# Cosine attention and routing in two token halves, the second behind the first half's dispatch

### What does this kernel compute?

```python
# layer 0, cosine attention: 8 heads of width 8
xn = (x - mean) * rsqrt(var + 1e-5) * ln_w + ln_b
q, k, v = split(xn @ w_qkv)                       # [n, 3 * 64]
q, k = l2norm(q), l2norm(k)                       # per head
attn = softmax(where(causal, 8.0 * q @ k.T, min)) # per sequence and head
x = x + (attn @ v) @ w_out
# layer 1, 160 experts, 8 for each token, over the normalised x
probs = sigmoid(x @ router_w.T + expert_bias)
top_w, top_idx = top_k(probs, 8)                  # normalised, times 2.5
h1 = silu(x @ w_gate[e])                          # only for tokens that chose e
routed = sum over the 8 of  top_w * (h1 @ w_down[e])
shared = silu(x @ w_gate_shared.T) @ w_down_shared.T
x = x + routed + shared
```

### What does the change do?

Layer 0 and the routing are put into one loop over the two halves on every engine: attention of steps 0 to 3, routing and slots of half 0, attention of steps 4 to 7, routing and slots of half 1. The barrier between the layers goes. POOL has only its zeroing left in the attention: ACT takes the square root of the variance and DVE inverts it, and DVE copies the values. The loops of the attention become straight code. The clearing of `slot_rows` for half 0 is moved ahead of the reordering of the weights, and the tiles are laid out anew, so that attention of half 1 may run while half 0 is dispatched.

```diff
+        def cos_vector(dve, layer, begin, end):
...
+            def padded(s):
+                dve.wait_ge(a_qkv.sem, a_qkv.at(0, s))
+                dve.wait_ge(a_av.sem, a_av.before(0, s - 1))
+                for n in range(4):
+                    dve.tensor_copy(VP[:, s % 2, :, n:8:4, DH * n:DH * n + DH],
+                                    QKV[:, :, 128:192].rearrange("p t (h d) -> p t h d", d=DH)[:, :, n:8:4, :]).then_inc(a_vp.sem, 1)
+            def step(i):
+                left = end - 1 - i
                 if left >= 1:
                     normal(i + 1)
+                if left >= 2:
+                    scale(i + 2)
+                if i > begin:
                     add(i - 1)
                 if left >= 3:
-                    front(i + 3)
+                    stats_of(i + 3)
                 if left >= 1:
-                    keys(i + 1, 1 - u)
+                    keys(i + 1, (i + 1) % 2)
                 if left >= 2:
                     squares(i + 2)
                 divide(i)
+                if left >= 2:
+                    padded(i + 2)
...
+        def cos_scalar(act, layer, begin, end):
+            def spread(s):
+                deviations(act, s, layer, first_eps[:, 0:1], EPS)
...
                 if left >= 2:
                     roots(i + 2)
+                if left >= 3:
+                    spread(i + 3)
...
         def middle_vector(dve):
             dve.memset(C9[:], 0.0)
             dve.memset(S8[:], 0.0)
-            own_tiles(dve)
             for h in range(HALVES):
+                cos_vector(dve, 0, HSTEPS * h, HSTEPS * h + HSTEPS)
+                if h == 0:
+                    own_tiles(dve)
+                dve.wait_ge(loaded_all, 16 * (len(weights) - FIRST_WEIGHTS))
                 route_half(dve, 0, h, nothing)
                 slots(dve, 0, h)
...
         def middle_scalar(act):
             for h in range(HALVES):
+                cos_scalar(act, 0, HSTEPS * h, HSTEPS * h + HSTEPS)
                 route_scalar(act, 0, h)
...
         def middle_gpsimd(pool):
-            pool.wait_ge(cleared, 16 * HALVES)
             for run in range(2):
                 for h in range(HALVES):
+                    pool.wait_ge(cleared[h], 16)
                     dispatch(pool, run, h)
...
         def middle_tensor(pe):
...
             for h in range(HALVES):
+                cos_tensor(pe, 0, HSTEPS * h, HSTEPS * h + HSTEPS)
+                pe.wait_ge(loaded_all, 16 * (len(weights) - FIRST_WEIGHTS))
                 route_tensor(pe, 0, h, nothing)
...
 # SP
+            clear(0)
             sp.dma_start(block_of[:, 0:INTER], whole[:, 0:INTER]).then_inc(blocked, 16)
...
+            clear(1)
+            sp.wait_ge(blocked, 16 * 11)
```

More of the change, by code:

```diff
@@ L82, in program @@
         both_eps = sb("both_eps", [P, 1])
+        first_eps = sb("first_eps", [P, 1])
+        CONSTANTS = 15
         ones = sb("ones", [P, P])
@@ L87, in program @@
         GATHER_AT = ARENA - TPI * 8 * D
-        GLRU_AT = 17808
+        GLRU_AT = 10320
         arena = sb("arena", [P, ARENA])
@@ L191, in program @@
         HML = view([P, 64, 3, DH], BF16)
-        Qs = view([P, 32, HROWS], BF16)
-        Ks = view([P, 32, HROWS], BF16)
         QT = view([P, 2, 2, 4, SEQ], BF16)
         KT = view([P, 2, 2, 4, SEQ], BF16)
-        VP = view([P, 2, TPI, 8, 32])
         PR = view([P, 2, 4, 384])
@@ L199, in program @@
         OT = view([P, SEQ])
+        assert used[0] <= GLRU_AT + 7 * W
+        used[0] = GATHER_AT
+        Qs = view([P, 32, HROWS], BF16)
+        Ks = view([P, 32, HROWS], BF16)
+        VP = view([P, 2, TPI, 8, 32])
         a_link = signal("a_link", 6)
@@ L219, in program, with stats_of, scale @@
         a_x = signal("a_x")
-        def cos_vector(dve, layer):
-            def front(s):
+        def cos_vector(dve, layer, begin, end):
+            def stats_of(s):
                 front_stats(dve, s, layer)
+            def scale(s):
+                invert(dve, s, layer)
                 front_scale(dve, s, layer)
@@ L268, in add @@
                 dve.wait_ge(a_y.sem, a_y.at(0, i))
-                xs = X[:, bass.ds(i * TPI, TPI), :].rearrange("p t d -> p (t d)")
+                xs = X[:, i * TPI:i * TPI + TPI, :].rearrange("p t d -> p (t d)")
                 dve.tensor_tensor(xs, psum[:, 0, :], xs, ALU.add).then_inc(a_x.sem, 1)
-            def step(i, u, first=False, left=STEPS):
+            def padded(s):
[6 more added lines that the diff above has]
+                left = end - 1 - i
                 if left >= 1:
                     normal(i + 1)
-                if not first:
+                if left >= 2:
+                    scale(i + 2)
+                if i > begin:
                     add(i - 1)
                 if left >= 3:
-                    front(i + 3)
+                    stats_of(i + 3)
                 if left >= 1:
-                    keys(i + 1, 1 - u)
+                    keys(i + 1, (i + 1) % 2)
                 if left >= 2:
@@ L284, in step @@
                 divide(i)
[L286 to L301, removed]
+                if left >= 2:
+                    padded(i + 2)
+            dve.wait_ge(constants, CONSTANTS + 3)
+            stats_of(begin)
+            scale(begin)
+            stats_of(begin + 1)
+            squares(begin)
+            padded(begin)
+            normal(begin)
+            scale(begin + 1)
+            stats_of(begin + 2)
+            keys(begin, begin % 2)
+            squares(begin + 1)
+            padded(begin + 1)
+            for i in range(begin, end):
+                step(i)
+            add(end - 1)
+            dve.wait_ge(a_x.sem, a_x.at(0, end - 1))
         def psum_b16(bank):
@@ L315, in split3 @@
             dve.tensor_tensor(parts[:, :, 2, :], rest, parts[:, :, 1, :], ALU.subtract).then_inc(done.sem, 1)
-        def cos_scalar(act, layer):
+        def cos_scalar(act, layer, begin, end):
+            def spread(s):
+                deviations(act, s, layer, first_eps[:, 0:1], EPS)
             def tokens(s):
@@ L349, in weigh, with step @@
                 act.activation(PR[:, n % 2], psum[:, 4:8, 0:384], ACT.Exp, scale=8.0).then_inc(a_exp.sem, 1)
-            def step(i, u, left=STEPS):
+            def step(i):
+                left = end - 1 - i
                 weigh(i, 0)
@@ L362, in step @@
                 if left >= 1:
-                    queries(i + 1, 1 - u)
+                    queries(i + 1, (i + 1) % 2)
                 if left >= 2:
                     roots(i + 2)
[L367 to L379, removed]
+                if left >= 3:
+                    spread(i + 3)
+            act.wait_ge(constants, CONSTANTS + 3)
+            spread(begin)
+            tokens(begin)
+            projected(begin)
+            roots(begin)
+            spread(begin + 1)
+            rows(begin)
+            queries(begin, begin % 2)
+            tokens(begin + 1)
+            projected(begin + 1)
+            roots(begin + 1)
+            spread(begin + 2)
+            for i in range(begin, end):
+                step(i)
         def cos_gpsimd(pool, layer):
@@ L384, in cos_gpsimd @@
             pool.memset(Ks, 0.0).then_inc(constants, 1)
[L385 to L410, removed]
         def rows_of(x, u, k):
@@ L453, in weigh_values, with cos_tensor @@
             return mm
-        def cos_tensor(pe, layer):
-            pe.wait_ge(constants, 17)
+        def cos_tensor(pe, layer, begin, end):
+            pe.wait_ge(constants, CONSTANTS + 3)
             def project(s):
@@ L508, in output, with step @@
                 mm.then_inc(a_y.sem, 1)
-            def step(i, u, first=False, left=STEPS):
+            def step(i):
+                u, left = i % 2, end - 1 - i
                 scores(i, u, 0)
                 scores(i, u, 1)
-                if not first:
+                if i > begin:
                     output(i - 1)
@@ L529, in step @@
                 values(i, u, 3)
[L531 to L546, removed]
+            front_tensor(pe, begin, layer)
+            project(begin)
+            pe.wait_ge(a_qkv.sem, a_qkv.at(0, begin))
+            transposes(begin)
+            front_tensor(pe, begin + 1, layer)
+            pe.wait_ge(a_qt.sem, a_qt.at(0, begin))
+            pe.wait_ge(a_kt.sem, a_kt.at(0, begin))
+            project(begin + 1)
+            for i in range(begin, end):
+                step(i)
+            output(end - 1)
         def earlier(layer):
@@ L1535, in program @@
         INCL = view([P, NE])
-        OWN_END = view([P, NE])
-        OWN = view([P, NE])
         DELTA = view([P, NE])
@@ L1541, in program @@
         JUNK2 = view([P, GROUP, NE], BF16)
-        XNH = view([P, TILES, D])
         EXT = view([P, W])
@@ L1546, in program @@
         RSTD = view([P, HTILES])
-        EWB = view([P, UNROLL, GROUP, EW])
         assert used[0] == GLRU_AT
@@ L1552, in program @@
         assert used[0] >= GLRU_AT + 7 * W
+        EWB = view([P, UNROLL, GROUP, EW])
```

(40 more changed lines are left out.)

### Where does the old version spend its time?

The page is one execution under the profiler, slowest core; times in us unless marked ns, Lnnn a source line. Parts: engine busy times, 40 slices in busy tenths (PEclk is TensorE's granted clock), DMA queues, the critical chain, the costliest instruction groups (busy, mean ns, idle before and its releaser), DMA issues.

```text
span 2560.6 us, 40203 instructions
## 1 busy us (share of the span) xinstructions
PE 1609.0 (63%) x13780; PEld 1072.6 (42%) x13780; DVE 1390.8 (54%) x3629; ACT 972.8 (38%) x1740; POOL 1079.4 (42%) x1177
## 2 busy tenths in 40 slices
PE   3775250688876553454788886521415678888884
PEld 2554140465654242233565664210314334545443
DVE  3556881423555677667532555552317666766646
ACT  2662010344434321220344433367763234444434
POOL 2000477775775773774775775572003000000001
PEclk8997565789987655655899987655758678998998
DMA  7995111799996111111899995110000000000001
GB/s 228 235 386 220 47 51 51 243 374 373 355 350 235 52 52 49 49 51 46 281 385 336 378 350 183 39 52 19 0 0 1 0 1 1 2 1 2 2 2 33
DMA packets 276790, 352.93 MB, mean 138 GB/s; under 512 B 68624, under 2 KB 161104, under 8 KB 276432
## 3 DMA queue, kind: packets, MB, share of 16 engines
q10 hardware_dynamic: 83984, 153.13, 16.6%
q1 hardware_dynamic: 159840, 130.08, 16.4%
q0 software_dynamic: 32768, 67.17, 8.0%
HBM read 201.35 MB, written 167.51 MB: 144 GB/s over the span
## 4 chain that ended last, share of the span: by engine, by line
PE 32%; DVE 21%; POOL 14%; ACT 13%; issue 11%; DMA 7%; SPq 1%; DVEq 0%; ACTq 0%; POOLq 0%
POOL arena L1819 8%; ACT arena L980 6%; POOL slot_rows L1808 5%; PE psum L448 4%; DMA arena<-expert_blocks 3%; PE psum L2039 3%; PE psum L1379 2%; DMA arena<-slot_results,SLOTS 2%; PE psum L2029 2%; PE psum L1990 2%; PE psum L1360 2%; PE psum L1006 2%; PE psum L432 2%; DVE X L1789 2%; DVE XN L590 1%
## 5 line engine op out<-in xcount | busy, mean ns | idle before, releaser
L1808 POOL DMA_INDIRECT slot_rows<-arena,SLOTS x512 | 514.4, 1005 | 328.3 <-issue 328.3
L1819 POOL DMA_INDIRECT arena<-slot_results,SLOTS x512 | 490.4, 958 | 242.8 <-issue 149.3
L1778 DVE COPY arena<-psum 128x512 f32<-128x512 f32 x288 | 195.5, 689 | 384.5 <-PE psum L2039 264.6
L1862 ACT ACTIVATE arena<-psum 128x512 f32<-128x512 f32 x288 | 172.0, 597 | 494.4 <-PE psum L1990 374.9
L169 POOL TENSOR_SCALAR rstd<-mv 128x4 f32<-128x4 f32 x32 | 6.8, 212 | 691.5 <-DVE mv L577 691.2
L1990 PE MATMUL psum<-ident,arena 128*128 128x128 f32 x1152 | 208.1, 309 | 90.8 <-DMA arena<-slot_rows 89.6
L2039 PE MATMUL psum<-arena 64*128 64x128 f32 x2304 | 224.2, 317 | 54.5 <-DVE arena L1778 54.1
L2029 PE MATMUL psum<-arena 128*64 128x128 f32 x2304 | 206.1, 304 | 31.9 <-DMA arena<-expert_blocks 31.7
L1789 DVE SCALAR_TENSOR_TENSOR X<-arena,WEIGHTS,X 128x128 f32<-128x128 f32 x512 | 180.0, 353 | 68.0 <-DMA arena<-slot_results,SLOTS 51.9
L2039 PEld LDWEIGHTS psum<-arena 64*128 64x128 f32 x2304 | 166.6, 203 | 109.3 <-issue 108.3
L1990 PEld LDWEIGHTS psum<-ident,arena 128*128 128x128 f32 x1152 | 134.2, 153 | 134.5 <-issue 70.1
(11 more groups left out here) (249 smaller groups left out, 3074.4 us busy)
## 6 DMA issues: line engine op xcount, KB each, us to landing
arena<-slot_rows ACTq DMA_DIRECT2D x288, 256.0 KB
slot_results<-arena ACTq DMA_DIRECT2D x288, 256.0 KB
arena<-expert_blocks SPq DMA_DIRECT2D x512, 96.0 KB
slot_rows<-zeros SPq DMA_DIRECT2D x2, 18432.0 KB, 80.1
arena<-own_blocks SPq DMA_DIRECT2D x44, 256.0 KB, 8.3
slot_rows<-arena,SLOTS POOLq DMA_INDIRECT x512, 2.2
arena<-slot_results,SLOTS POOLq DMA_INDIRECT x512
expert_blocks<-in_expert_w SPq DMA_DIRECT2D x1, 7680.0 KB, 26.2
```

The costliest lines, as they stand in the source:

```text
L1778: dve.tensor_copy(YSB[:, p].rearrange("p (c h) d -> p h c d", h=2), psum[:, first:first + 2, 0:256].rearrange("p h (c d) -> p h c d", c=2) ...
L1808: pool.indirect_dma_start(out=slot_rows[h], out_offset=bass.IndirectOffsetOnAxis(ap=slots_of(t, k), axis=0), in_=XNH[:, t], in_offset=None ...
L1819: pool.indirect_dma_start(out=GATHERED[:, t % TPI, k], out_offset=None, in_=slot_results[h], in_offset=bass.IndirectOffsetOnAxis(ap=slots_ ...
L1862: act.activation(XSBT[:, g % 2], psum[:, g % 2, :], ACT.Copy).then_inc(c_xt.sem, 1)
```

### What were the times without the change?

| | |
|---|---|
| median of three runs | 2568.3 us (2567.03 to 2568.91) |
| the profiled execution | 2562.49 us, its span 2560.6 us |
| busy over the span | PE 63%, DVE 54%, POOL 42%, ACT 38% |
| 150 to 200 us (attention) | of 50 us: PE 40.45, ACT 31.32, DVE 22.57, POOL 1.52 busy, granted clock 0.93 |
| 300 to 350 us (routing, dispatch) | PE 21.79, ACT 7.07, DVE 40.66, POOL 38.72, granted clock 0.55 |
| 400 to 450 us (dispatch alone) | PE, ACT and DVE 0.00, POOL 37.81, granted clock 0.50 |
| 550 to 600 us (experts) | PE 45.10, ACT 21.95, DVE 15.51, POOL 37.79, DMA share 1.04 |

### What happened to the run time?

New time over old: 0.984, so faster.

The changed kernel takes 2524.33 us (median of 8 runs, 2521.77 to 2528.28), beside it the kernel before 2566.45 us (2562.01 to 2568.91): ratio 0.984, 95% interval 0.9829 to 0.9851, so 42 us less. The profiled execution took 2526.73 us, its span is 2524.9 us, 35.7 us under the span before. The two profiled executions are not the medians (that of before lies 4.0 us under its median, that of after 2.4 us above), which makes up the difference between 35.7 and 42.

The account below looks back on a forecast made before the run. A series of attention, routing of half 0 and POOL's dispatch was taken to bound the first expert at 459; overlapped, 233 plus about 3, 103.8 and 84.3 us gives 424, some 34 us earlier: 2535 us, range 2522 to 2551.

Parts of the forecast that it names:

- first expert: Start of the experts on PE: near 425 instead of 459, 34 us earlier, released by routing and ranking of half 1.
- start of the first dispatch: POOL's dispatch of half 0: starts near 204 instead of 285.95, with half 0's attention ending near 127; landed before 377.
- VectorE through with half 0: DVE after routing and slots of half 0: free at 233 instead of 315.2, four attention steps (82.1 us) earlier.
- statistics and attention of half 1: DVE after half 0: about 3 us of statistics plus 103.8 us of attention with its own pipeline start and end, until 340.
- routing and ranking of half 1: DVE after half 1's attention: 84.3 us, until 424, then releasing PE in place of the dispatch.
- the pipeline's start and end: Attention of half 1: the split costs a second pipeline start of 21.7 us, included in the 103.8 us.
- The work moved to VectorE and ScalarE: Attention: DVE's added copies and inversions are small beside its idle half; the square roots sit next to others on ACT.
- The way to the other side: Half 1's attention stays at 1.2 GHz (some 45 us more) or is held up by dispatch: 2579 us; chance of slower 0.05.
- From the first expert on: Experts to end of kernel: work and limits as before, so nearly all 34 us should arrive at the end.

### Why was the prediction right?

**The cause.** With every other edit of the change in place but the whole attention ahead of the routing, the kernel took 2563.8 us beside 2564.5 us before; with the attention in halves it took 2524.3 us beside 2566.5 us. Some 39 of the 42 us are the overlap of the second half's attention with the first half's dispatch on GpSimd; all other edits together brought between nothing and 6 us. In the kernel before, the first expert waited for that dispatch (286 to 455 us), while routing was done at 399.5 us. The changed kernel begins the dispatch 85 us earlier, at 201, and fills the time beside it with attention.

One edit that goes with it is easily overlooked: the earlier clearing of `slot_rows`. The kernel before let no dispatch start until both halves were cleared, and these transfers landed at 180.8 and 229.6 us, the second of them behind the 201 us at which the changed kernel now starts; there half 0 is cleared by 82.4 us. The old order of the clearing was not put back alone. Since a dispatch held back to 225.7 us cost 3.0 us between medians, an estimate is that most of the gain would have stayed.

**Which row now sets the end.** The prediction said that routing of the second half, no longer the dispatch, would release the first expert. It does: VectorE ends the last ranking at 416.35 and TensorE starts the experts at 416.56, while the dispatch has been through since 369. Copies that held VectorE back by 19.5 us cost 20.7 us. Zeroings of 23 us on GpSimd ahead of the dispatch, which then began 24.6 us later, cost 3.0 us between medians, and the same zeroings in the kernel before cost 21 us.

**The sum.** The prediction put the first expert 34 us earlier, near 425, and the time at 2535 us with the range of 2522 to 2551. The first expert came at 416.6, 42 us earlier. The mechanism is the one forecast; the time came out 11 us lower, near the edge of the range, 8 us of it by these terms and 2 us because the kernel before took 2566.5 us in eight runs and not the 2568.3 of the first three:

| term | predicted | measured |
|---|---|---|
| start of the first dispatch | 204 | 201.0 |
| VectorE through with half 0 | 233 | 230.3 |
| statistics and attention of half 1 | 3 + 103.8 | 101.9 |
| routing and ranking of half 1 | 84.3 | 84.1 |
| first expert | 425 | 416.6 |

The term that was mis-sized is the attention of a half, 106.8 us against 101.9, by taking the pipeline's start and end from the kernel before. There the first scaling to the first exponential took 52.78 - 23.27 = 29.5 us; now it takes 50.90 - 25.30 = 25.6 us for the first half and 259.22 - 233.72 = 25.5 us for the second. What differs in the rows: GpSimd's power took 1.01 us and two hand-overs for every inversion, where the square root on ScalarE and the reciprocal on VectorE are ready before the second step needs them; and in the profiled execution TensorE's second group of projections ran at full clock (1.5 instead of 2.9 us), 1.4 of the 4 us. The end of the pipeline gave 1.2 us, with the barrier gone: before, the last addition of the attention began at 207.16 and the routing at 209.10, 1.9 us later; in the second half now 331.54 and 332.27, 0.7 us.

Part of it is luck. In two other executions with the same attention the half took 103.4 and 105.0 us, with copies ahead of it and with the dispatch held back, so that it was shorter than forecast in every execution read, by 1.8 to 4.9 us, and how much shorter depends on the execution.

In the first half little of it arrives, since its first scaling waits longer at the start of the kernel (25.30 instead of 23.27): the routing began at 125.8 where the prediction had the attention end at 127. The other 1.5 us by which the first dispatch came earlier than forecast lie in routing. The kernel before has there a table load of ScalarE of 1.28 us (at 214.03) and VectorE waited 1.7 us for ScalarE; the changed kernel has no load at that place and VectorE waited 0.4 us. These steps were read from traces and not tried one by one.

**The work moved to VectorE and ScalarE.** It was taken to be small, and is: a step still lasts 20.1 to 20.4 us by the exponentials (50.90, 71.05, 91.48), as in the kernel before (154.98 - 72.83 = 82.2 us for four). That the move brings nearly nothing by itself didn't make it dispensable. With it undone in the split kernel the time was 2658.4 us in a single execution, because GpSimd takes its instructions in order and the second half's first two small operations stood behind 128 transfers; VectorE waited 136.8 us for them. The prediction counted the move's cost and said nothing of this, its main use.

**The way to the other side.** The prediction's way to be slower than before was that attention of the second half runs at half the clock throughout, or is held up by the dispatch. It does start from a granted clock of 0.50 (200 to 250 us) but has 0.88 in 250 to 300. Its first two steps last 20.14 and 20.43 us beside the dispatch (exponentials at 259.22, 279.36 and 299.79) and 20.15 and 20.43 us without it (50.90, 71.05 and 91.48). GpSimd took 166.9 us from the first to the last of its 128 transfers beside the attention, and 167.5 us before. In this pair of executions neither slows the other.

**From the first expert on** the lead was said to arrive at the end nearly in full: 42.2 us at the first expert, 42 us between the medians. Between the two profiled executions only 35.7 us arrive; 42.6 are still there at the recurrence behind the experts, and the rest goes in later stages that the change leaves alone, in executions 4.0 us under and 2.4 us above their medians. The two executions' distances from their medians make up those 6 us; where in the later stages they arise was not followed.

### What carries over to other kernels?

When one engine issues a long row of transfers and the others wait, look for work of an earlier layer that can be cut along the same lines as the transfers; its price is one more start and end of its pipeline (here 20 us: the halves hold VectorE 103.9 and 101.9 us, the whole attention in the same code 185.4), and it must be less than the hole. Before that, clear the issuing engine of every small operation of the work that is to run beside it: an engine that takes its instructions in order turns 1.2 us of work into a wait of 137 us. And after such a change name the new row that sets the end: here a delay of VectorE's row counts in full and one of the dispatch hardly, so the next saving is to be sought in VectorE's attention and routing. That a saving there counts in full, as a delay does, was not tried; by the rows it can do so only until the dispatch, through at 369, sets the start of the experts again.

### What did the runs show of the hardware?

The start of the attention differs between executions of the same instructions by TensorE's clock. The projections come in groups of eight matmuls, one group a step. The first groups of the second half on PE's timeline, first in the changed kernel and then in the one whose dispatch was held back by 23 us of zeroings:

```profile
237.05 2.93 PE L464 MATMUL psum<-w_w_qkv,XT 128*128 128x192 f32 x8 [0.87 <-ACT XT L344]
253.45 1.54 PE L464 MATMUL psum<-w_w_qkv,XT 128*128 128x192 f32 x8 [1.03 <-DVE arena L264]
```

```profile
239.98 2.93 PE L466 MATMUL psum<-w_w_qkv,XT 128*128 128x192 f32 x8 [0.87 <-ACT XT L346]
257.14 2.90 PE L466 MATMUL psum<-w_w_qkv,XT 128*128 128x192 f32 x8 [1.03 <-issue]
273.45 1.57 PE L466 MATMUL psum<-w_w_qkv,XT 128*128 128x192 f32 x8
```

The same eight matmuls take 1.54 us at a granted clock of 1.00 (2.4 GHz) and 2.90 us at 0.50 (1.2 GHz), and the step up came before the second group in one execution and after it in the other; the granted clock from 230 to 262 us was 0.61 and 0.52. The half then took 101.9 and 105.0 us; the second group itself accounts for 1.4 of the 3.1 us, the rest was not broken down. The first half shows the same: its second group took 1.54 us in the one execution and 2.90 us in the other, ahead of any delay. The Trainium skill (TensorE: Matmul & The Clock Gate, "What's actually happening") says that the engine's default state is throttled and that the moment of its release varies from run to run. The trace agrees with both: the clock stood at 0.50 from 400 to 450 us of the kernel before, where TensorE did nothing (0.00 us busy), and the step up fell before the second group in one execution and behind it in the other.

A busy VectorE hardly slowed the dispatch here. In the changed kernel POOL issued 40 transfers in each 50 us beside the attention (250 to 350 us, VectorE 25.5 and 24.5 of 50 us busy), and in the kernel before, with TensorE, VectorE and ScalarE idle, 41 (400 to 450 us). The Trainium skill (SBUF — State Buffer, "SBUF: two separate sides") warns that transfers issued from GpSimd starve while VectorE runs fp32 copies from SBUF to SBUF. No run here isolates that. The attention has four such copies of 128x64 a step (0.49 us together), they stood beside the dispatch, and no more of a loss than 1 transfer in 41 can be seen.
